# A graph kernel: 210 instead of 192 dense edge groups, twelve accumulators, first-pass results copied to SBUF

### What is the reference?

```python
x = layernorm(x + hyperbolic_mean(x, src, dst, edge_weight))      # layer 0
x = layernorm(x + gcn_moe_batchnorm(x, src, dst, ...))            # layer 1
x = layernorm(x + lightgcn(x, src, dst))                          # layer 2
x = layernorm(x + gin(x, src, dst, ...))                          # layer 3
# at the core of layers 1 to 3: agg[v] = sum of scale[src] * x[src] over the edges with dst == v
```

### What was edited?

- `SPANS` gets a third entry, the chunks of 128 edges in a unit. 210 groups are dense: the first 48 as whole units of 512 edges (4 chunks), 162 as two units of 256: 372 units in twelve stretches. 181 groups stay sparse.
- Six accumulators in PSUM instead of five; the sixth takes the third window buffer's place, so two window buffers are left.
- When the first pass ends, ScalarE copies each accumulator to SBUF (`hold`), and the second pass waits for that copy (`held_made`). VectorE adds the first pass's units from the copies, 6 a step, and the second pass's from PSUM, 12 a step.
- The dense products are spread over the first 165 of 181 steps in proportion to a weight of columns + 40 (`products_by`), and the tile parts over the steps of the block before (`tile_step`).
- Sparse windows have 80 columns (`SW`) instead of 128. The node numbers of six windows are loaded at once.
- The preparation follows: the reach of a sparse group is tested against 80 columns, the first 48 groups' bases come from whole groups, two more spans' keys are computed, and VectorE waits for the zero fill of the four tables before its first comparison, since the zeros' source now lies in a buffer that it writes.

```diff
-SPANS = ((14, 6), (9, 7), (7, 9), (6, 11), (6, 12), (5, 14), (5, 15), (4, 17), (4, 19), (4, 20))
+SPANS = ((4, 5, 4), (4, 9, 4), (7, 7, 2), (7, 9, 2), (7, 11, 2), (6, 13, 2),
+         (6, 14, 2), (5, 16, 2), (4, 17, 2), (4, 18, 2), (4, 19, 2), (4, 20, 2))
-PASSES, BANKS, PARTS = 2, 5, 3
+PASSES, BANKS, PARTS = 2, 6, 3
-UNITS_A_STEP = 24
+DENSE_STEPS = SPARSE - 16
+HELD_A_STEP, LAST_A_STEP = 6, 12
+HOLD_TILE = NT + 2
+SW = 80
...
+        weight_of = [COLS[b // NB * BANKS + c] + 40 for b in range(BLOCKS) for c in range(BANKS)]
+        whole_weight = sum(weight_of) * TB * PARTS
...
+        products_by = lambda step: sum(e * DENSE_STEPS <= step * whole_weight for e in product_ends[1:])
+        last_step = lambda q: min(i for i in range(DENSE_STEPS) if products_by(i + 1) >= (q + 1) * TB * PARTS)
...
+                def hold(c):
+                    act.wait_ge(chunk_done, DONE0 + (layer - 1) * CHUNKS + chunk_of(0, NB - 1, c) + 1)
+                    act.activation(held[c], bank[c][:, 0:COLS[c]], ACT.Copy).then_inc(held_made, 1)
...
                 for n in range(TILES + 1):
+                    if 0 <= n - HOLD_TILE < BANKS:
+                        hold(n - HOLD_TILE)
...
-                        if b % NB == 0:
-                            pe.wait_ge(unit_added, ADDED0 + (layer - 1) * NU + (SLOTS * T0[n - BANKS + 1] if n >= BANKS else 0))
+                        if b == 0:
+                            pe.wait_ge(unit_added, ADDED0 + (layer - 1) * NU)
+                        if b == NB:
+                            pe.wait_ge(held_made, HELD0 + (layer - 1) * BANKS + c + 1)
...
                 for step in range(SPARSE):
-                    for m in range(PER_STEP * step, min(PER_STEP * (step + 1), BLOCKS * PER_BLOCK)):
+                    for m in range(products_by(step), products_by(step + 1)):
                         products(m)
                     pe.wait_ge(msg_in[step % SLOTS], msg_at(layer, step))
-                    after(pe, added, (layer - 1) * SPARSE + step - 2)
+                    after(pe, added, (layer - 1) * SPARSE + step - 1)
                     pe.wait_ge(hot_ready, (layer - 1) * SPARSE + step + 1)
-                    window(step % 3, step % SLOTS, step % 3, chunks_in(step)).then_inc(summed, 1)
+                    window(step % 2, step % SLOTS, hot[:, step % 3, :, :], chunks_in(step), SW).then_inc(summed, 1)
...
-                for k in range(2):
-                    dve.tensor_scalar(lhs[:, s % 2, k, :], iota_b[:, :], low_key[:, ds(u * 2 + k, 1)], None, ALU.is_equal)
+                chunks, span = CHUNKS_OF[n], NT * WIDTH[n]
+                for k in range(chunks):
+                    at = u * chunks + (C0[n] - U0[n] * chunks + k)
+                    dve.tensor_scalar(lhs[:, s % 2, k, :], iota_b[:, :], low_key[:, ds(at, 1)], None, ALU.is_equal)
...
+            dve.wait_ge(sums_zero, 16 * KC)
             spans(dve, compare)
...
-                        j = dve.tensor_scalar(hot[:, i % 3, k, :], iota[:, :], rel_t[:, at:at + 1], None, ALU.is_equal)
+                        j = dve.tensor_scalar(hot[:, i % 3, k, :], iota[:, WIN - SW:WIN], rel_t[:, at:at + 1], None, ALU.is_equal)
...
+                        of = bank[c] if p else held[c]
...
-                        dve.tensor_tensor(acc[:, ds(base[u], w)], acc[:, ds(base[u], w)], bank[c][:, at:at + w], ALU.add)\
+                        dve.tensor_tensor(acc[:, ds(base[u], w)], acc[:, ds(base[u], w)], of[:, at:at + w], ALU.add)\
...
-                    todo = max(min(whole, done + UNITS_A_STEP), wanted)
+                    todo = min(whole, done + (HELD_A_STEP if done < SLOTS * T0[BANKS] else LAST_A_STEP))
```

More of the change, by code:

```diff
@@ L51 @@
 NU = DTURNS * SLOTS
-GD = NU * UE // GE
+NKEY = C0[-1]
+GD = NKEY // KC
+WHOLE = sum(SLOTS * t for t, _, k in SPANS if k == KC)
 SPARSE = NG - GD
@@ L67 @@
 assert NB * TB == NT and TURNS * SLOTS + 1 == NG and EREST % 64 == 0
-assert max(COLS) <= 512 and PASSES * BANKS == len(SPANS) and DTURNS < TURNS and PER_STEP * BLOCK_STEPS == PER_BLOCK
-assert BLOCKS * BLOCK_STEPS <= SPARSE and GD <= 2 * P
+assert max(COLS) <= 512 and PASSES * BANKS == len(SPANS) and DTURNS < TURNS
+assert GD <= 2 * P and SW <= WIN and WHOLE <= P and all(c % KC == 0 for c in C0)
+assert CHUNKS_OF == [KC] * T0.index(WHOLE // SLOTS) + [2] * (len(SPANS) - T0.index(WHOLE // SLOTS))
 def program(nc, x, src, dst, edge_weight, W_conv, b_conv, gate_W, gate_b, W1e, b1e, W2e, b2e,
@@ L181, in program @@
         at0 = NCOL + PACK * wide
[L182 to L186, removed]
+        blank = part(work, 3096, (3 * T0W,))
+        rhs = [part(shared, at0, (2 * wide,), bf16), part(work, 4000, (2 * wide,), bf16)]
+        lhs = part(shared, at0 + wide, (2, KC, P), bf16)
+        key = part(shared, at0 + wide + KC * P, (NKEY,))
+        assert at0 + wide + KC * P + NKEY <= 11392 and 4000 + wide <= 6192 and 3096 + 3 * T0W <= 3584
+        assert all(CHUNKS_OF[n] * NT * WIDTH[n] <= 2 * wide for n in range(len(SPANS)))
         iota_c = part(work, 2066, (wide,), f16)
@@ L214, in program @@
         base_bc = part(acc, at0 + 3 * KC + GE, (NG,), i32)
-        low_key = part(acc, at0 + 3 * KC + GE + NG, (2 * NU,))
-        assert at0 + 3 * KC + GE + NG + 2 * NU <= NPAD
+        low_key = part(acc, at0 + 3 * KC + GE + NG, (NKEY,))
+        assert at0 + 3 * KC + GE + NG + NKEY <= NPAD
         e_at = 0
@@ L241, in program @@
         rows0 = part(work, 0, (3, KC, T0W))
-        hot = part(work, 4656, (3, KC, WIN))
+        hot, hot_x = part(work, 3072, (3, KC, SW)), part(work, 3072, (KC, WIN))
+        held_at = 3072 + 3 * KC * SW
+        held = [part(work, held_at + sum(COLS[0:n]), (COLS[n],)) for n in range(BANKS - 1)]
+        held.append(part(shared, held_more, (COLS[BANKS - 1],)))
+        assert held_at + sum(COLS[0:BANKS - 1]) <= 6192 and held_more + COLS[BANKS - 1] <= 10752
         rel_x = part(work, 6192, (KC,))
@@ L534, in _ @@
                 near = min(max(GD - q * P, 0), m)
-                for of, a, z in ((g_far, 0, near), (g_extra, near, m)):
+                for of, a, z in ((g_far, 0, near), (g_past, near, m)):
                     if a < z:
@@ L1237, in sums, with window @@
             def sums(layer):
-                def window(at, rs, hs, chunks):
+                def window(at, rs, of, chunks, width):
                     for k in range(chunks):
-                        i = pe.matmul(win[at][:, 0:WIN], msg[:, rs, k, :], hot[:, hs, k, :],
+                        i = pe.matmul(win[at][:, 0:width], msg[:, rs, k, :], of[:, k, :],
                                       start=(k == 0), stop=(k == chunks - 1))
@@ L1723, in sums @@
                 ready = [last_step(chunk_of(n // BANKS, NB - 1, n % BANKS)) + 1 for n in range(len(SPANS))]
-                asked = [chunk_of(1, 0, n) * TB * PARTS // PER_STEP for n in range(BANKS)]
+                ready[0:BANKS] = [max(ready[n], tile_step[HOLD_TILE + n]) for n in range(BANKS)]
                 for n in range(TB):
@@ L1727, in sums @@
                 make_hot(0)
-                done = 0
+                done, made = 0, TB
                 for i in range(SPARSE):
@@ L1731, in sums @@
                         make_hot(i + 1)
-                    tile_parts(TB + i)
-                    base = dve.value_load(base_row[0:1, GD + i:GD + i + 1], min_val=0, max_val=N - 1)
+                    for n in range(made, tiles_by(i)):
+                        tile_parts(n)
+                    made = tiles_by(i)
+                    if i % SLOTS == 0:
+                        _, bases = nc.values_load_multi_w_load_instructions(
+                            base_row[0:1, GD + i:GD + min(i + SLOTS, SPARSE)], engines=[mybir.EngineType.DVE], min_val=0, max_val=N - 1,
+                            skip_runtime_bounds_check_because="a group's base is one of its edges' destination nodes")
                     dve.wait_ge(summed, first_window + i + 1)
```

108 lines of the change are left out of this document (66 added, 42 removed).

### Where does the old version spend its time?

How to read it: one execution, slowest core, us unless ns; L and a number is a source line. 1 busy time by engine, 2 the same in 40 slices (tenths; PEclk the granted TensorE clock), 3 DMA queues, 4 the chain that set the end, 5 groups by cost and what they waited for, 6 DMA issues and landing times. The chain is left out here.

```text
span 7991.9 us, 132850 instructions
## 1 busy us (share of the span) xinstructions
PE 5060.7 (63%) x32092; PEld 3580.7 (45%) x32093; DVE 3914.0 (49%) x17800; ACT 1935.0 (24%) x5420; POOL 5477.0 (69%) x4519
## 2 busy tenths in 40 slices
PE   0666666666666764277588549504775874775885
PEld 0555555555555553144344448402443443443444
DVE  4766666677777775622332563235224235223224
ACT  1333333344444553311011003202110102000103
POOL 0788888888888886377577571466775774775773
PEclk5888888888889887699799659757997996997998
DMA  7566666666666776666354117414443444443542
GB/s 213 61 65 65 68 69 74 75 83 85 87 94 95 101 105 125 221 186 190 117 182 156 48 43 200 131 45 158 151 152 106 158 142 132 151 150 100 166 158 80
DMA packets 945186, 957.03 MB, mean 120 GB/s; under 512 B 252756, under 2 KB 829883, under 8 KB 944722
## 3 DMA queue, kind: packets, MB, share of 16 engines
q0 software_dynamic: 316896, 288.98, 25.8%
q1 hardware_dynamic: 282692, 491.24, 19.1%
q10 hardware_dynamic: 345134, 171.70, 7.7%
HBM read 606.42 MB, written 327.65 MB: 117 GB/s over the span
## 5 line engine op out<-in xcount | busy, mean ns | idle before, releaser
L727 POOL DMA_INDIRECT work<-table,src_t x2385 | 2431.5, 1019 | 945.7 <-issue 713.7
L760 POOL DMA_INDIRECT sums<-work,idx x1564 | 2465.9, 1577 | 689.6 <-issue 384.8
L1256 PE MATMUL pp<-shared 128*128 128x378 bf16 (+8 forms) x8820 | 1928.0, 373 | 512.6 <-DMA shared<-counts 206.9
L1256 PEld LDWEIGHTS pp<-shared 128*128 128x128 bf16 x8820 | 899.5, 102 | 1352.0 <-issue 554.9
L1240 PE MATMUL pp<-work 128*128 128x128 f32 x4770 | 741.5, 304 | 744.6 <-DMA work<-table,src_t 544.8
L1678 DVE TENSOR_TENSOR acc<-acc,pp 128x128 f32 x597 | 172.3, 289 | 2012.7 <-PE pp L1240 2011.3
L1240 PEld LDWEIGHTS pp<-work 128*128 128x128 f32 x4770 | 657.8, 209 | 932.2 <-DMA work<-table,src_t 701.3
L1156 PE MATMUL pp<-acc 128*128 128x130 f32 x3128 | 554.8, 332 | 448.4 <-ACT work L913 448.4
L984 ACT ACTIVATE shared<-shared 128x128 bf16<-128x128 f32 x588 | 180.5, 307 | 2429.2 <-DVE shared L1685 1603.2
L1156 PEld LDWEIGHTS pp<-acc 128*128 128x128 f32 x3128 | 483.3, 235 | 470.7 <-issue 470.7
L913 ACT ACTIVATE work<-pp 128x520 f32<-128x520 f32 x391 | 236.2, 604 | 1328.8 <-DMA sums<-work,idx 1326.8
(11 more groups left out here) (307 smaller groups left out, 7022.8 us busy)
## 6 DMA issues: line engine op xcount, KB each, us to landing
shared<-counts SPq DMA_DIRECT2D x84, 661.5 KB
work<-table,src_t POOLq DMA_INDIRECT x2385
shared<-counts SPq DMA_DIRECT2D x42, 882.0 KB
shared<-counts SPq DMA_DIRECT2D x42, 840.0 KB
shared<-counts SPq DMA_DIRECT2D x42, 798.0 KB
shared<-counts SPq DMA_DIRECT2D x42, 787.5 KB
shared<-counts SPq DMA_DIRECT2D x42, 756.0 KB
shared<-counts SPq DMA_DIRECT2D x42, 735.0 KB
```

Source lines behind the costliest of these rows:

```text
L727: pool.indirect_dma_start(out=msg[:, i % SLOTS, k, :], out_offset=None, in_=table, in_offset=bass.IndirectOffsetOnAxis(ap=src_t[:, at:at + ...
L760: pool.indirect_dma_start(out=sums0[k], out_offset=bass.IndirectOffsetOnAxis(ap=picked, axis=0), in_=rows, in_offset=None, bounds_check=NP ...
L1256: i = pe.matmul(bank[c][:, 0:COLS[n]].rearrange("p (k w) -> p k w", w=PACK * w), x3[:, b % 2, h, part3, :], ring[:, q % RING, 0:TB * COLS[ ...
```

### How fast was the old version?

| | us |
|---|---|
| median of 3 runs | 7995.45 (7989.22 to 7995.82) |
| profiled execution | 7993.52 |
| its span, first to last instruction | 7991.9 |
| POOL busy | 5477.0 (69%) |
| PE busy | 5060.7 (63%) |
| DVE busy | 3914.0 (49%) |
| ACT busy | 1935.0 (24%) |
| mean granted TensorE clock | 0.823 |

### Did it help?

Change in run time: -7.4%.

The changed kernel took 7407.11 us (median of 4 runs) where the kernel before took 7995.64 (4 runs); the ratio is 0.9263, with a 95% interval of 0.9244 to 0.9281. One of the four executions stood at 12,566.91 us with a mean granted clock of 0.468; it is in the median and left out of the ratio. The forecast was 7432, 25 us too high. The profiled execution took 7409.2 us, with a span of 7407.6.

The account below looks back on a forecast made before the run. POOL's gathers were taken to bound the three later layers: 957 + 11.5 = 968.5 us each, 2905.5 against 3475 (-570); with +8 for layer 0, 7993.5 us becomes 7431, forecast 7432. Range 7380 to 7610 us.

Parts of the forecast that it names:

- three terms of a layer: Each later layer before the change: 794 gather intervals (1053 us), a stall in the middle (66) and a tail (43).
- Gathers (957 a layer): In each later layer, 722 gather intervals at 1.326 us would take 957 us.
- The middle stall (66 to 0): Between a later layer's passes, POOL's 66 us stall becomes 0: second pass waits only for copies, six additions stay hidden.
- The tail (11.5): Behind a later layer's last gather, 7.5 us remain, or 7.5 + 26 with all lag; taken 11.5.
- the 4 us of stall: Near a later layer's end, 14 steps of 12 units lag 26 us, costing POOL 4 us of waiting.
- Rival B: At each later layer's end, all 26 us of VectorE's lag remain: +66, 7498 us; chance 0.13.
- TensorE (4.5 of 5.30): In later layers, TensorE's step takes 4.5 us, under POOL's 5.30 for four gathers.
- Rival A: In later layers TensorE becomes the bound, 71 us a layer more: 7645 us; chance 0.13.
- C: In later layers, held additions block gathers: 57 us a layer, +170, 7602 us; chance 0.03.
- D: In later layers TensorE drops to its lower clock: 478 us a layer more, 8866 us; chance 0.03.
- E: A unit or sparse group exceeds its width, so an extra loop runs each layer: at least 352 us, 7784; chance 0.01.
- Layer 0 (+8): Layer 0 and its preparation lengthen by 8 us: +6 for the scatters, +2 ahead of the first scatter.

### Why was the prediction right, and where its steps were off?

The three terms of a layer were the right ones, and the time fell where the prediction said. That the total came within 25 us is in part luck: the layers were forecast 36 us too long and the rest 14 us too short.

- **Gathers (957 a layer).** Right: 951.2, 951.1 and 953.2 us for 722 intervals, 1.318 us each. The 1.326 taken from the layers before included the wider comparisons; with 128 columns the interval returns to 1.325. The prediction called the narrower window only a help to VectorE's step and gave the gathers nothing for it; it was worth 13 us in all.
- **The middle stall (66 to 0).** The size was right, the weight of the two reasons was not. The prediction began with TensorE waiting for the copy alone; with that copy and 24 additions a step 39 us of stall stay. The step that carried the result was the next one, six additions under the beat. In the changed kernel all that TensorE waits for at the middle of layer 1 (3680 to 3890) is gathered rows, 22.2 us in 18 pieces.
- **The tail (11.5).** It was 4.6. Two terms were too large. A step with 12 units took 6.4 us and not 7.15, so thirteen steps (83.6 us against 68.5) lagged 15 us and not 26, which the ring held, and the 4 us of stall did not come. And the last landing was priced with a row of 4.33 us; the last window began 1.7 us after the last gather's issue had ended (4308.46 to 4310.12). Rival B is what remains when this fails: with 24 a step there were 19 us of waits at the end of layer 1 (21.1 less 7 x 0.30).
- **TensorE (4.5 of 5.30).** Held, with less room than forecast. In the steady stretch:

```profile
L1295 PE MATMUL pp<-shared 128*128 128x480 bf16 (+4 forms) x1049 | 219.9, 362 | 0.0
L1277 PE MATMUL pp<-work 128*128 128x80 f32 x456 | 61.9, 279 | 31.2 <-DMA work<-table,src_t 31.2
```

  This is 3900 to 4200, 57 steps (groups by line): 3.86 and 1.09 us a step, overlapping to 4.72 (268.75 us busy). The products were priced at 3.64, the window at 0.56 to 0.89. Rival A did not come; 219 groups show how close it lies, and the products put into 121 steps show its price.
- **Rivals C, D and E.** Gathers beside held additions, then without them (groups by line, 3712 to 3892 and 3900 to 4200):

```profile
L757 POOL DMA_INDIRECT work<-table,src_t x137 | 139.0, 1014 | 41.8 <-issue 40.3 <-PE pp L1277 1.5
```

```profile
L757 POOL DMA_INDIRECT work<-table,src_t x229 | 231.7, 1012 | 69.8 <-issue 69.8
```

  2 ns apart: additions with both inputs in SBUF did not hold the gathers, as the 8 ns of the earlier trace rows had it. (Tile parts with two SBUF inputs run in both windows; from 4227 to 4308, where there are only additions from PSUM, a gather takes 1009 ns.) The clock in the layers was 0.92 to 0.93, and 2169 = 3 x 723 gathers ran, none beyond.
- **Layer 0 (+8).** The step that missed: it was +20. The first scatter came 5.0 us later (216.89 to 221.91; 2 was priced), the stretch of scatters grew by 14.1 (6 was priced), and 0.9 came behind it. (That stretch ends at 3161 us in the kernel before, not at some 3130.) Of these only the 14.1 can be told from chance. In the seven profiled executions with this same layer 0, two of the changed kernel and five of its edits, the first scatter begins anywhere from 221.5 to 238.5 us, while the stretch takes 2954.4 to 2961.7. The scatters' excess over the 1.556 us of narrow units was scaled with the one-hot columns, 17%, from 33 us. Against the 1.557 that is left without wide comparisons it went from 31 us (1.577) to 44 (1.585), by 40%, while VectorE's time in these comparisons grew from 415 to 466 us, by 12%. By stretches, the mean scatter is 13 ns longer from 300 to 800 us (1.555 to 1.568) and 26 ns from 2300 to 2800 (1.601 to 1.627), where the same steps now have units of 512 edges or of more columns. Why the excess grew more than the work that causes it stays open.

### What carries over to other kernels?

Where one engine's queue feeds the bound engine through a ring, ask how long the longest step of that queue is against the beat, not how much work it has: here the same additions cost 62 us a layer in bunches of 24, 4 in bunches of 12 and nothing in bunches of 6 and 12. A copy that frees a buffer early is worth what it lets you spread; by itself it moved 3 us. And size the bound engine's relief by its neighbour's full-clock rate: with TensorE 97% busy nine dense groups more still paid 138 of 142 us in the layers (and lost some 15 in layer 0), and past the beat each step lost what it was too long: 0.55 us in 121 steps are 66 us a layer.

### What did the runs show of the hardware?

- A narrower window hardly helped TensorE. In the same stretch with 128 columns:

```profile
L1277 PE MATMUL pp<-work 128*128 128x128 f32 x448 | 62.6, 283 | 30.6 <-DMA work<-table,src_t 30.6
```

  283 ns against 279 for 80 columns: these f32 matmuls, each with weights of its own (206 ns a load on the page of the profile), do not go by their columns between 80 and 128.
- A comparison of 2 columns on VectorE took 283 to 285 ns, and one of 98 x 5 to 98 x 20 columns 552 to 558 on average; beside the small ones a scatter took 1.557 us, beside the wide ones 1.585. In the kernel before it goes by width: 1.555 us from 300 to 800 (98 x 6 columns), 1.636 from 2800 to 3120 (98 x 19 and 98 x 20).
